# Attention scores contracted over all 128 rows, with masked keys for every group of four heads

## The edit

A score product now reads all 128 rows of a chunk of queries. The masked keys of a group of four heads therefore must be zero in all rows but those heads' own, so each group has a set for itself: 4 instead of 2 masking products per sequence in the self layer, 8 instead of 4 in a cross layer. The masks are twice as wide, and the signal `k_diag` counts groups. The rest of the schedule is as it was.

```diff
-            ph.signals(v_ps=1, ..., qkT_sb=1, k_diag=G // 2)
+            ph.signals(v_ps=1, ..., qkT_sb=1, k_diag=G)
...
-        self_mask = sb("self_mask", [128, HG])
-        cross_mask = sb("cross_mask", [128, 2 * HG])
+        self_mask = sb("self_mask", [128, 2 * HG])
+        cross_mask = sb("cross_mask", [128, 4 * HG])
... S, TensorE
-                        pe.wait_ge(sem["k_diag"], ph.at("k_diag", s, g // 2))
+                        pe.wait_ge(sem["k_diag"], ph.at("k_diag", s, g))
...
-                        rows = slice(g % 2 * 64, g % 2 * 64 + 64)
-                        keys = kdiag[rows, s, HG * (g // 2):HG * (g // 2 + 1), :]
-                        mm = pe.matmul(sbank[:, :], qkT[rows, s, g * 2 // ph.groups, :],
-                                       keys.rearrange("p h t -> p (h t)"), start=not ph.causal, stop=True)
+                        mm = pe.matmul(sbank[:, :], qkT[:, s, g * 2 // ph.groups, :],
+                                       kdiag[:, s, HG * g:HG * (g + 1), :].rearrange("p h t -> p (h t)"),
+                                       start=not ph.causal, stop=True)
... kT, GpSimd
-                    for g in range(ph.groups // 2):
-                        chunk = g * 4 // ph.groups
-                        mask = self_mask[:, :] if ph.kind == "self" else cross_mask[:, g % 2 * HG:(g % 2 + 1) * HG]
+                    for g in range(ph.groups):
+                        chunk, k = divmod(g, ph.groups // 2)
+                        mask = (self_mask if ph.kind == "self" else cross_mask)[:, k * HG:(k + 1) * HG]
                         P.tensor_tensor(kdiag[:, s, HG * g:HG * (g + 1), :], bc(qkT[:, s, 2 + chunk, :], 1, HG),
                                         bc(mask, 2, T), ALU.mult).then_inc(sem["k_diag"], 1)
... lay_out
-    r["self_mask"] = (rows[:, None] % 64 // SELF_D == np.arange(HG)[None, :]).astype(np.float32)
-    r["cross_mask"] = (rows[:, None] % 32 // 4 == np.arange(2 * HG)[None, :]).astype(np.float32)
+    own = rows[:, None] // SELF_D == np.arange(2 * HG)[None, :]
+    r["self_mask"] = np.where(own, 1.0, 0.0).astype(np.float32)
+    head = 2 * HG * (rows % 32 // 4 // HG) + HG * (rows // 64) + rows % 32 // 4 % HG
+    own = head[:, None] == np.arange(4 * HG)[None, :]
+    r["cross_mask"] = np.where(own, 1.0, 0.0).astype(np.float32)
```

More of the change, by code:

```diff
@@ L177, in build_decoder @@
         if ph.kind in ("self", "cross"):
-            ph.signals(v_ps=1, v_sb=1, ov_sb=G, po_ps=G, qk_ps=1, qk_sb=1, qkT_ps=1, qkT_sb=1, k_diag=G // 2)
+            ph.signals(v_ps=1, v_sb=1, ov_sb=G, po_ps=G, qk_ps=1, qk_sb=1, qkT_ps=1, qkT_sb=1, k_diag=G)
         if ph.kind == "cross":
```

## The program it belongs to

```python
# self, index 0
scores = jnp.einsum('bqhd,bkhd->bhqk', Q, K)           # 16 heads of 16
scores = jnp.where(causal[None, None], scores, -jnp.inf)
# cross, index 1 and 4
q = apply_axial_rope(q, pos_map)
k = apply_axial_rope(k, ctx_pos_map)
logits = jnp.einsum('bqhd,bkhd->bhqk', q, k) * scale   # 32 heads of 8
w = jax.nn.softmax(logits, axis=-1)
attn = jnp.einsum('bhqk,bkhd->bqhd', w, v)
x = _layernorm(x + attn.reshape(b, n, 256) @ Wout + bout)
```

## The kernel as it stood

| | before |
|---|---|
| time, median of 3 | 262.42 us (260.67 to 263.43) |
| span of the profiled execution, slowest core | 259.6 us (cores 253.7 to 259.6) |
| TensorE matmul busy | 226.7 us, 87%, 1448 instructions |
| TensorE weight load busy | 145.9 us, 56% |
| VectorE busy | 175.6 us, 68%, 450 instructions |
| ScalarE busy | 121.5 us, 47%, 289 instructions |
| GpSimd busy | 68.4 us, 26%, 91 instructions |
| chain that ended last | PE 65%, DVE 15%, issue 7%, POOL 5%, ACT 4%, DMA 2% |
| mean granted TensorE clock by core | 0.941 to 0.965 |

### Profiler output for the unedited kernel

One profiled execution on the slowest core, in us unless ns is written; L12 is line 12 of the kernel. 1 busy time (PEld: TensorE's weight loads), 2 busy tenths in 40 slices (PEclk: granted clock), 3 DMA queues, 4 the chain that ended last, 5 costly groups with the idle time before them and its releaser, 6 DMA issues.

```text
span 259.6 us, 4323 instructions; the slowest of 8 cores (253.7 to 259.6 us)
## 1 busy us (share of the span) xinstructions
PE 226.7 (87%) x1448; PEld 145.9 (56%) x1448; DVE 175.6 (68%) x450; ACT 121.5 (47%) x289; POOL 68.4 (26%) x91
## 2 busy tenths in 40 slices
PE   6669999999999998978899889989999999973662
PEld 6233455465544547957787778978566444442131
DVE  0283667667657871784388666798796876769983
ACT  2043455446465666477333144243354465554450
POOL 3040407216201000230375031466314600012111
PEclk9786999999999999999999999999999999999555
DMA  5899996000040009300000000000004000000001
GB/s 145 208 262 333 306 311 213 1 3 0 0 164 0 4 0 353 135 0 3 0 1 4 0 0 3 0 3 0 0 0 177 9 0 3 0 0 3 1 0 40
DMA packets 9365, 17.43 MB, mean 67 GB/s; under 512 B 4256, under 2 KB 6560, under 8 KB 8320
## 3 DMA queue, kind: packets, MB, share of 16 engines
q1 hardware_dynamic: 9344, 17.16, 20.8%
HBM read 16.89 MB, written 0.26 MB: 66 GB/s over the span
## 4 chain that ended last, share of the span: by engine, by line
PE 65%; DVE 15%; issue 7%; POOL 5%; ACT 4%; DMA 2%; SPq 0%; POOLq 0%; DVEq 0%; ACTq 0%
PE bank L556 15%; PE bank L565 8%; PE bank L589 6%; PE bank L729 3%; PE bank L464 3%; PE bank L634 3%; PE bank L521 3%; PE bank L525 3%; PE bank L596 3%; DMA w_self<-in_self_qkv 2%; PE bank L694 2%; POOL kdiag L1360 2%; PE bank L652 2%; PE bank L584 1%; PE bank L647 1%
## 5 line engine op out<-in xcount | busy, mean ns | idle before, releaser
L1059 DVE TENSOR_REDUCE row_max<-bank 128x4 f32<-128x512 f32 x48 | 33.0, 688 | 19.3 <-PE bank L556 17.9
L556 PE MATMUL bank<-kdiag,qkT 64*128 64x512 f32 x80 | 44.8, 653 | 0.3 <-issue 0.2
L842 ACT ACTIVATE probs<-shifted 128x512 f32<-128x512 f32 x48 | 30.3, 631 | 25.1 <-DVE shifted L1067 24.5
L1067 DVE TENSOR_TENSOR shifted<-bank,row_max 128x512 f32<-128x512 f32 x48 | 33.2, 691 | 4.2
L851 ACT COPY probsT<-bank 128x256 f32<-128x256 f32 x96 | 30.5, 370 | 6.8 <-PE bank L565 6.1
L565 PE MATMUL bank<-ident,probs 128*128 128x128 f32 x192 | 30.8, 283 | 0.0
L1375 POOL TENSOR_TENSOR rs<-var,minus_half 128x1 f32<-128x1 f32 x12 | 6.6, 547 | 90.5 <-DVE var L1127 90.5
L565 PEld LDWEIGHTS bank<-ident,probs 128*128 128x128 f32 x192 | 21.3, 143 | 8.5 <-issue 7.2
L859 ACT COPY ov_sb<-bank 128x128 f32<-128x128 f32 x40 | 10.6, 266 | 20.3 <-PE bank L589 19.5
L1360 POOL TENSOR_TENSOR kdiag<-qkT,cross_mask 128x512 f32<-128x512 f32 x16 | 17.2, 1106 | 3.1 <-ACT qkT L810 3.1
L589 PE MATMUL bank<-probsT,v_cross 128*32 128x128 f32 x256 | 15.3, 284 | 2.0 <-ACT probsT L851 1.7
(11 more groups left out here) (206 smaller groups left out, 436.8 us busy)
## 6 DMA issues: line engine op xcount, KB each, us to landing
raw<-in_lat_o SPq DMA_DIRECT2D x1, 2048.0 KB, 17.4
w_lora_w<-in_lora_w SPq DMA_DIRECT2D x1, 1280.0 KB, 19.4
raw<-in_lat_kv SPq DMA_DIRECT2D x1, 1024.0 KB, 8.9
w_lora_w<-in_lat_q SPq DMA_DIRECT2D x1, 1024.0 KB, 11.2
w_lora_w<-in_lora_w SPq DMA_DIRECT2D x1, 1024.0 KB, 4.9
raw<-in_bit_gate SPq DMA_DIRECT2D x1, 1024.0 KB, 6.0
raw<-in_bit_val SPq DMA_DIRECT2D x1, 1024.0 KB, 8.5
raw<-in_bit_out SPq DMA_DIRECT2D x1, 1024.0 KB, 11.7
```

The costliest lines, as they stand in the source:

```text
L556: mm = pe.matmul(sbank[:, :], qkT[rows, s, g * 2 // ph.groups, :], keys.rearrange("p h t -> p (h t)"), start=not ph.causal, stop=True)
L842: nc.scalar.activation(probs[:, g % 2, :, :], shifted[:, g % 2, :, :], ACT.Exp, scale=float(ph.scale)).then_inc(sem["p_exp"], 1)
L1059: V.tensor_reduce(row_max[:, g % 2, :], s_bank[g % 2][:, :].rearrange("p (h t) -> p h t", h=HG), AX_X, ALU.max).then_inc(sem["row_max"], 1)
L1067: V.tensor_tensor(shifted[:, g % 2, :, :], s_bank[g % 2][:, :].rearrange("p (h t) -> p h t", h=HG), bc(row_max[:, g % 2, :], 2, T), ALU.su ...
```

## Timing with the edit

Run time went up by 2.3%.

| | before | after |
|---|---|---|
| time, median | 262.46 us (260.67 to 263.43) | 268.97 us (267.49 to 269.95) |
| ratio | 1 | 1.0234, 95% interval 1.0195 to 1.0273 |
| span of the profiled execution, slowest core | 259.6 us | 266.3 us |
| TensorE matmul busy | 226.7 us | 219.7 us |
| VectorE busy | 175.6 us | 177.9 us |

The change made the kernel 6.5 us slower. The kernels were timed on different chips, each beside runs of the kernel before; what is compared across them is the ratio, or stretches of the trace.

What follows compares the result with a forecast made beforehand. The prediction took the order of TensorE's work to bound the attention loops. With 8.6 us lost to GpSimd delays against 5 won by the score product, it forecast 3.6 us slower: 266.0 us, range 260.5 to 270.5.

Steps and rivals of the forecast that it cites:

- Who bounds the loops: Attention loops: the order of TensorE's work bounds the kernel, the score product being on the chain of waits nearly every time.
- The gain of the full-row product: Forty score products: 0.18 us less each, at most 7.2 us, of which 5 us come through past waits for the softmax.
- The delays on GpSimd: Cross layers: doubled masked keys delay in-order work at three places, sum 8.9 us, 8.6 us lost after slack.
- The rotated query's addition in the first cross layer: Behind eight masking products instead of four it starts 3.4 us later; the query's transpose and next scores wait behind it.
- The inverse deviation in the second cross layer: Directly behind the masked keys; four more products delay it by 4.1 us, with all in-order work behind.
- the last sequence: Eight masks end 2.3 us after the addition started before; the addition may shorten from 1.64 to 0.72 us, so 1.4 us lost.
- the other cross sequence: The cross sequence outside the three delays: it has room for the additional masks, so no loss was counted.
- The clock: TensorE: stalls of 3 to 4 us might lower its clock and cost more; no size given.
- The start: Self layer: it has room for the additional masks, so no loss was counted.
- The path to the other side: Full 0.18 us and as much again in forty places, half the delays absorbed: near 257 us; faster by over 1% had 0.13.

## Looking back

### Why the prediction was right in its direction, and where its terms were off

**The main cause.** The kernel became 6.5 us slower (262.5 to 269.0 us) because GpSimd, which works in order, now makes eight masked-key products in one block where it made four, ahead of small steps that TensorE and VectorE wait for. TensorE waits 3.0, 4.2 and 3.2 us at three places where it waited 0.2 us at most. With the same products, the last four of each cross layer moved behind the addition of the rotated query, the kernel took 254.4 us (ratio to before 0.9705). So the place of that work costs about 14 us, and the better score product hides half of it. The 14 us are three delays behind the masks, of 3.3, 4.0 and 2.9 us against a kernel with the full-row product and no additional mask, and 3 to 4 us in which TensorE runs at a lower clock behind the first two waits.

**Who bounds the loops: right.** TensorE's order was forecast to bound the attention loops. The full-row product with no additional mask took the kernel to 0.9553 of its time, interval 0.9428 to 0.9679.

**The gain of the full-row product: right in kind, taken too small.** The forecast was 0.18 us in each of forty places, of which 5 of 7.2 us would come through, the rest being lost to waits for the softmax. On the chain the product went from 1.05 to 0.86 us, and the transpose behind it from 0.26 to 0.11. Between GpSimd's first and last inverse deviation (the step of the layer norm that GpSimd computes) the product alone gave 6.8 us, and about 3 us more ahead of them, in the start and the self layer. No share of a third was lost to the softmax: 32 places at 0.18 us would be 5.8 us in full. The query projection that served as the measure for a product over all rows, 0.87 us, is two products of 256 columns and not one of 512; the full-row score product took the same, 0.86 us. The Trainium skill's page TensorEngine Tiling (Array Packing), section Key Properties, says that a change of tiling mode drains the engine; the two shorter pieces on the chain agree with that, the trace does not show the drain itself.

**The delays on GpSimd: two of three right.** The rotated query's addition in the first cross layer was forecast 3.4 us late behind the masks; the distance from the inverse deviation in front of it grew from 5.25 to 8.56 us, by 3.3. The inverse deviation in the second cross layer was forecast 4.1 us late; it came 4.0 us later (7.59 to 11.58 us behind the addition of the keys). For the last sequence 1.4 us were forecast to the end of that addition. Its start came 3.1 us later behind the inverse deviation (6.41 to 9.53 us), it became 0.92 us shorter as forecast (1.64 to 0.72 us), and so its end came 2.2 us later. The failed step is the length of the block, taken as 8.2 us by doubling the 4.08 us of four masks. It took 9.05 us: a VectorE instruction beside it, which had stretched the addition before, now stretched the masks, so that the same collision was only moved. Against the kernel with the full-row product and no additional mask, in which the addition starts 5.73 us behind the inverse deviation, its end is 2.9 us late. That the other cross sequence has room for its masks was right: with eight of them the addition comes 0.5 us later behind the inverse deviation than with four (9.96 and 9.49 us), and the next stretch is 0.5 us shorter.

**The clock: named as a possibility, left out of the sum.** That is the step whose term was missing. Behind waits of 3.0 and 4.2 us the granted clock was 0.50 and 0.58 for 4 us each. With idle products on TensorE in these two waits, GpSimd's blocks being as long as before, it stayed at 1.00 and the kernel took 266 us: about 3 us of the loss were the lower clock and not the wait. Behind the third wait, of 3.2 us, the clock fell on three of the eight cores, which took 1.6 us longer.

**The start: forecast to have room, and had none.** The self layer also makes four masks in a row instead of two. They run beside VectorE's chain of tiny angle instructions, which then take about 1 us each, and `v_self` (the values of the self layer), for which TensorE waits, comes 5.1 instead of 3.5 us after the first mask. The timeline of the kernel after, with the same forms at 0.17 us outside the masking:

```profile
12.08 0.17 DVE L958 TENSOR_SCALAR turns<-turns 128x8 f32<-128x8 f32 x1
12.29 0.17 DVE L959 TENSOR_SCALAR ang<-turns 128x8 f32<-128x8 f32 x1
...
13.28 4.03 POOL L1359 TENSOR_TENSOR kdiag<-qkT,self_mask 128x512 f32<-128x512 f32 x4 [10.55 <-ACT qkT L804]
13.30 1.05 DVE L968 TENSOR_SCALAR ang<-ang 128x8 f32<-128x8 f32 x1
14.38 0.96 DVE L958 TENSOR_SCALAR turns<-turns 128x8 f32<-128x8 f32 x1
15.38 0.96 DVE L959 TENSOR_SCALAR ang<-turns 128x8 f32<-128x8 f32 x1
16.37 0.96 DVE L960 TENSOR_SCALAR turns<-ang 128x8 f32<-128x8 f32 x1
...
18.25 0.17 DVE L965 SCALAR_TENSOR_TENSOR ang<-turns,ang 128x8 f32<-128x8 f32 x1
18.53 0.42 DVE L993 TENSOR_TENSOR v_self<-bank,w_self 128x256 f32<-128x256 f32 x1
19.10 0.66 PE L434 MATMUL bank<-ident,xs 128*128 128x128 f32 x2 [3.44 <-DVE v_self L993]
```

With the second half of the masks made late in the self layer as well as in the cross layers, the kernel took 251.8 us instead of 254.4. The first inverse deviation came 2.7 us earlier, of which 2.2 us are `v_self` coming sooner after the first mask (3.0 instead of 5.2 us); what the rest is was not isolated.

**The sum.** Forecast: 8.6 us lost, 5 won, 3.6 us slower. Measured between the two landmarks: 6.8 us won and about 14 lost (208.4 to 222.4), 7.3 net; in the start 3 won and 3 lost. Both sides were taken too small, by 5 and 8 us, and the errors mostly cancelled. On the side of the loss they are the clock (3 to 4 us), the start (3 us) and the last sequence (0.8 us more than forecast against the kernel before, 1.5 against the one with the full-row product). That is why 266.0 us came near 269.0: the direction was right, and so were two causes, the dearer half-row product and the in-order wait behind the masks, but two costs were missing, and the nearness of the number is in part luck. The path to the other side was added up wrongly too: forty times twice 0.18 us won and half of 8.6 us lost give about 252 us and not 257.

### What to carry to other kernels

Before adding work to an engine that is 26% busy, look not at its share but at what stands behind the new work in its order and when that is next waited for; work with a late consumer goes behind work with an early one, and here that alone was worth 14 us, turning 2.3% slower into 3% faster. When a wait of some microseconds is forced on TensorE, count the lower clock behind it as a term of its own. A matmul that fills the array may be cheaper than one of half the rows with the same columns, if those around it use the full array.

### What the runs showed of the hardware that was not expected

**The clock can stay down for long under half-row products.** With doubled masks ahead of the waited-for steps and 64-row products, seven of eight cores lost another 10 to 14 us in one execution. One of them ran 28 us of work without a pause at a granted clock of 0.50 to 0.56, after a wait of 2.2 us. With 128-row products the same stretch, behind a wait of 3.2 us, took 17.6 to 19.2 us instead of 19.0 to 29.5: the granted clock was 1.00 there on five cores and fell for about 4 us on the three others (0.64 on one of them). With the masks late and the 64-row products kept, no core slowed down. In these runs it took both, a wait and this form of product. Where it struck differs by core: on cores 1, 5 and 7 behind the last wait on the masks, on cores 2, 3, 4 and 6 in the first cross layer, where a stretch of 10.2 us before took 19.5 to 19.6. Why one of the eight cores was spared in this execution, and four in another, is open.

**Tiny VectorE instructions wait for whole GpSimd products.** A 128x8 operation between SBUF tiles took 0.17 us alone and 0.96 us beside a masking product of 1.0 us, while the row maximum and the shift, which read PSUM, stayed at 0.69 us in all kernels. The Trainium skill's page SBUF — State Buffer, section Who interferes with whom, says that GpSimd and some forms of VectorE instruction take a shared port pair for a whole instruction. The trace agrees: 0.96 us is about the length of one masking product.
